# 64-wide attention: probabilities multiplied by inverted sums on GpSimd, three of eight transposed copies on VectorE, six probability buffers

## The chip, the cores and the metric

One core of one Trainium2 chip (trn2) runs the whole program. The metric is the time of one execution on the device in microseconds (us); the kernel before was timed in 3 runs. Engines are called as in the profile: PE (TensorE, matmul; PEld is its weight load), DVE (VectorE), ACT (ScalarE), POOL (GpSimd) and SP (SyncE, which here only issues transfers).

## What is computed

Four batch elements of 256 tokens by 256 columns, in fp32, go through four layers. Layers 0 and 3 (called x) are gated attention with 16 heads of width 64 over a 256x128 context, then a feed forward; layer 1 has causal attention with rotary positions (16 heads of width 16, called self), attention over the context (16 heads of width 8, called cross) and a gated feed forward; layer 2 (mem) attends to the context with one head. Cut to the attention of layers 0 and 3, the part that the change touches:

```python
sim  = jnp.einsum('bhid,bhjd->bhij', q, k)
sim  = jnp.where(media_mask[:, None, None, :], sim, neg_inf)
attn = jax.nn.softmax(sim, axis=-1)
out  = jnp.einsum('bhij,bhjd->bhid', attn, v)
x = x + jnp.tanh(attn_gate) * (out @ Wo)
```

## The kernel before

Two batch elements are in SBUF at a time (slots s = 0, 1), and a loop runs twice over pairs of them (`ITERS`). `schedule()` writes out one list of steps, and every engine walks its part of that list in the same order; semaphores tie the engines together. There is no planner: an engine never does a later step while an earlier one of its own waits.

An attention stage has 32 heads, 16 of each slot. A head goes through these steps:

- **scores** (PE, L605 for x, L627 for self, L635 for cross): two tiles of 128x256 into one of four PSUM banks. For x, two heads are issued together. Scores of head n wait until the bank of head n-4 has been read (by DVE for x and self, by ACT for cross).
- **masked** (DVE, L1161; L1167 for cross): adds the mask and finds the row maximum. Two `masked` buffers: head n waits for the exponential of head n-2.
- **probs** (ACT, L994): the exponential, for x with the row sums. It writes one of `PROBS` buffers, and waits until the transposes of the head that used the buffer before are done. For x and mem DVE then inverts the sums (L1180), and for x multiplies both probability tiles by them in place (L1189). self and cross leave that to the end: their value products also sum the probabilities, and DVE divides whole banks (L1206 to L1212).
- **probsT**: PE turns the probabilities through a matmul with the identity (L664: four 128x128 blocks, three for self) into one of three PSUM banks; a copy to SBUF follows, on ACT (L902), or on DVE (L1175) for the heads with n % 8 in (1, 4) in self and cross.
- **values**: for every four heads PE multiplies the turned probabilities by v (L701 for x, L709 for self, L715 for cross) into the one bank of this kind. Then DVE empties it: after every four heads for x (L1199, one copy), every eight heads for self and every sixteen for cross (reciprocal L1206 and products). The next value products wait for that.

The heads are skewed in the list. At step i of a stage stand scores of head i, probs of head i-1, probsT of head i-`LAG_T`, and when i-`LAG_O` closes a group of four, the values of that group:

```python
PROBS, PTS, SMALL, MASKED = 5, 8, 8, 2
MOVES, MOVED = 8, (1,4)
LAG_T, LAG_O = 4, 7
narrow = [PHASES[head_at[n][0]] in ("self", "cross") for n in range(len(head_at))]
by_dve = [narrow[n] and n % MOVES in MOVED for n in range(len(head_at))]
```

So the order of ACT is: exponential of head i-1, then the copy of head i-`LAG_T`. The order of DVE at one step is: masked of head i, inversion and multiplication of head i-1, its probsT copy if it has one, the emptying of the value bank. POOL has little to do: the roots of the norms (L1038), and two memsets per slot (L1042, L1043) after the last value products of that slot in the first x stage of an iteration, so the first pair falls into the middle of that stage.

Below, the two x stages of an iteration are called phase 0 and phase 4. In the first iteration their scores start at 49.3 and 433.2 us.

Of the kernel before, what the change touches and what calls it, by code (L numbers as in the profile page):

```python
# [53 lines left out]
PROBS, PTS, SMALL, MASKED = 5, 8, 8, 2  # L54
MOVES, MOVED = 8, (1,4)
LAG_T, LAG_O = 4, 7
# [3 lines left out]
def schedule():  # L60
# [19 lines left out]
    def attention(phase, heads, filler=()):  # L80
# [3 lines left out]
        for i in range(len(items) + LAG_O):  # L84
# [119 lines left out]
NO_BANK = {"stats", "norm", "rotary", "ksplit", "qsplit", "probs", "fuse", "out_rest", "ff2_rest"}  # L204
# [19 lines left out]
def fused_layers(  # L224
# [34 lines left out]
    with ExitStack() as ctx:  # L259
# [53 lines left out]
        for s in range(SLOTS):  # L313
# [60 lines left out]
        def sem(name):  # L374
# [6 lines left out]
        probs_ready = sem("probs_ready")  # L381
        values_done = sem("values_done")
# [17 lines left out]
            *filled, *drained, negmax_ready, exp_ready, probs_ready, values_done, h_ready, var_ready,  # L400
# [64 lines left out]
        narrow = [PHASES[head_at[n][0]] in ("self", "cross") for n in range(len(head_at))]  # L465

        by_dve = [narrow[n] and n % MOVES in MOVED for n in range(len(head_at))]

        def divided_no(n):

            return n + 1 - sum(narrow[:n + 1])
# [96 lines left out]
        def _(pe):  # L568
# [77 lines left out]
            def probs_transposed(phase, s, hd):  # L646
                key, n = ("probsT", phase, s, hd), head_no(phase, s, hd)
                wait_free(pe, key)
                if narrow[n]:

                    pe.wait_ge(exp_ready, n + 1)
                else:

                    pe.wait_ge(probs_ready, divided_no(n))
# [245 lines left out]
        def _(act):  # L900
# [17 lines left out]
            with act.Fori(0, ITERS) as it:  # L918
                for step in vector_order:
# [56 lines left out]
                    elif kind == "probs":  # L976
# [7 lines left out]
                        if n >= SMALL and not narrow[n] and not narrow[n - SMALL]:  # L984

                            act.wait_ge(probs_ready, divided_no(n - SMALL))
                        for t in range(TT):
# [3 lines left out]
                            else:  # L991
                                scores, sign = bank_of(key)[:, t * T:t * T + cols], 1.0
                            summed = {} if narrow[n] else {"accum_out": sums[:, n % SMALL, t:t + 1]}
                            last = nc.scalar.activation(probs[:, n % PROBS, t, 0:cols], scores, ACT.Exp,  # L994
                                                        bias=negmax[:, n % SMALL, t:t + 1], scale=sign, **summed)
# [17 lines left out]
        def _(pool):  # L1013
# [35 lines left out]
        def _(dve):  # L1049
# [47 lines left out]
            with dve.Fori(0, ITERS) as it:  # L1097
# [8 lines left out]
                for step in vector_order:  # L1106
# [63 lines left out]
                    elif kind == "probsT" and by_dve[head_no(phase, s, i)]:  # L1170
                        n, cols = head_no(phase, s, i), 3 * P if what == "self" else 2 * T

                        dve.wait_ge(values_done, readers_no(n - PTS))
                        wait_filled(dve, step)
                        copy(probsT[:, n % PTS, 0:cols], bank_of(step)[:, 0:cols]).then_inc(drained[unit[step][0]], 1)  # L1175
                    elif kind == "probs" and not narrow[head_no(phase, s, i)]:
# [3 lines left out]
                        recip = nc.vector.reciprocal(rsum[:, n % SMALL, :], sums[:, n % SMALL, :])  # L1180
                        if what == "mem":

                            recip.then_inc(probs_ready, 1)
                            continue
                        then(recip)
                        for t in range(TT):
                            cols = (t + 1) * P if what == "self" else T
                            p_t = probs[:, n % PROBS, t, 0:cols]
                            last = ts(p_t, p_t, rsum[:, n % SMALL, t:t + 1], None, ALU.mult)  # L1189
                        last.then_inc(probs_ready, 1)  # L1190
                    elif kind == "values":
# [8 lines left out]
                        elif what in ("self", "cross"):  # L1200

                            rsums, divided = h[s][:, 0, :], h[s][:, 1, :]
# [4 lines left out]
                            if what == "self":  # L1207
                                then(tt(divided, O[:, 0:T], rsums, ALU.mult))
                                for e in range(2):
                                    last = tt(hT[s][:, e, i // 2, :], divided, expert[:, s, e, :], ALU.mult)  # L1210
# [173 lines left out]
```

## Time and profile before

| | |
|---|---|
| time, median of 3 runs | 1053.43 us (1052.74 to 1056.79) |
| span of the profiled execution | 1056.3 us, 16567 instructions |
| what lies around its span | not given apart; the longest run is 0.5 us above the span |
| busy share of PE, PEld, DVE, ACT, POOL | 92%, 68%, 50%, 48%, 4% |
| chain that ended last, by engine | PE 63%, DVE 23%, issue 7%, ACT 5%, POOL 1% |
| same chain, lines of the attention | L1161 8%, L664 6%, L1189 5%, L715 3%, L635 3%, L994 2%, L701 2% |
| mean granted clock of TensorE | 0.963 |

How to read it: the shares are means over stages that have different limits. The granted clock is 1.00 when TensorE runs at 2.4 GHz and 0.50 at 1.2 GHz. The span of the profiled execution is 2.9 us longer than the median run, so differences are worked out inside the trace and put on the median. In a timeline a row is one instruction or several alike in a row (xcount), from its start to the end of the last; PE's matmuls overlap, so the distance from start to start tells its pace. The idle time in square brackets stands before the row's first instruction.

### The profile page before, as it was taken

To read this page: it belongs to the slowest core of one execution; us is meant where nothing else is said; L and a number is where in the kernel's file an instruction comes from. 1 tells how busy PE (TensorE), PEld (TensorE's weight loads), DVE (VectorE), ACT (ScalarE), POOL (GpSimd) and SP (SyncE) were. 2 spreads that over 40 slices of the span, in tenths; PEclk is the share of its full clock that TensorE was granted. 3 is DMA by queue.
4 is the path that set the end of the run, shared out by engine and by line. 5 is a ranking of instruction groups with operands and counts; after the bars stand their busy time and mean duration, and the time that the engine had idled before them with its cause. 6 is when DMAs were issued, how large, how long until landed. Compare 5 with 4: busy or idle time off the path is not lost.

```text
span 1056.3 us, 16567 instructions
## 1 busy us (share of the span) xinstructions
PE 968.7 (92%) x5840; PEld 722.4 (68%) x5840; DVE 523.5 (50%) x1861; ACT 503.1 (48%) x1310; POOL 37.3 (4%) x56
## 2 busy tenths in 40 slices
PE   4998999998989999899979989999889899898998
PEld 3765886566658776667856658766666687676676
DVE  2198246576554214594122963466755431148920
ACT  2597213664651024793335962157467210449921
POOL 3000100000000001000000010000000000010000
PEclk9999999697999999999989999998979999999999
DMA  7210313000000020000322003310000000200022
GB/s 238 99 54 2 113 35 133 1 2 1 1 1 1 1 80 1 1 1 2 120 65 81 2 1 120 113 48 2 2 1 2 2 1 0 80 1 1 2 75 75
DMA packets 25398, 41.14 MB, mean 39 GB/s; under 512 B 2496, under 2 KB 18960, under 8 KB 25312
## 3 DMA queue, kind: packets, MB, share of 16 engines
q1 hardware_dynamic: 22656, 33.25, 9.3%
q0 software_dynamic: 912, 3.51, 1.0%
q10 hardware_dynamic: 1744, 3.28, 0.9%
q8 instruction: 50, 0.82, 0.3%
q14 instruction: 36, 0.29, 0.1%
HBM read 38.98 MB, written 1.05 MB: 38 GB/s over the span
## 4 chain that ended last, share of the span: by engine, by line
PE 63%; DVE 23%; issue 7%; ACT 5%; ACTq 1%; POOL 1%; DMA 0%; SPq 0%; DVEq 0%; POOLq 0%
PE bank L726 33%; PE bank L742 10%; DVE masked L1161 8%; PE bank L664 6%; DVE probs L1189 5%; PE bank L715 3%; PE bank L635 3%; PE bank L751 3%; ACT probs L994 2%; PE bank L701 2%; DVE qT L1199 1%; DVE h L1206 1%; PE bank L709 1%; PE bank L627 1%; DVE rsum L1180 1%
## 5 line engine op out<-in xcount | busy, mean ns | idle before, releaser
L994 ACT ACTIVATE probs<-masked,negmax 128x256 f32<-128x256 f32 (+1 forms) x384 | 176.4, 483 | 28.6 <-DVE negmax L1161 28.5
L664 PE MATMUL bank<-ident,probs 128*128 128x128 f32 x976 | 166.7, 299 | 20.4 <-DVE probs L1189 14.5
L664 PEld LDWEIGHTS bank<-ident,probs 128*128 128x128 f32 x976 | 109.1, 147 | 74.4 <-issue 54.7
L902 ACT ACTIVATE probsT<-bank 128x512 f32<-128x512 f32 (+1 forms) x228 | 127.8, 566 | 49.2 <-PE bank L664 48.8
L1161 DVE CUSTOM_DVE_ANT_0 masked<-bank,media 128x256 f32<-128x256 f32 x256 | 97.2, 419 | 64.2 <-PE bank L605 64.2
L726 PE MATMUL bank<-hT,w_gu 128*128 128x256 f32 (+1 forms) x384 | 84.7, 381 | 3.5 <-DVE hT L1143 3.5
L1189 DVE TENSOR_SCALAR probs<-probs,rsum 128x256 f32<-128x256 f32 x256 | 80.9, 358 | 4.6
L726 PEld LDWEIGHTS bank<-hT,w_gu 128*128 128x128 f32 (+1 forms) x384 | 68.0, 179 | 19.1 <-DVE hT L1143 4.0
L605 PE MATMUL bank<-kT,qT 64*128 64x256 f32 x512 | 71.5, 399 | 5.2 <-DVE negmax L1161 4.2
L701 PE MATMUL bank<-probsT,v 128*64 128x256 f32 x512 | 65.4, 400 | 3.4 <-ACT probsT L902 3.4
L1167 DVE TENSOR_REDUCE negmax<-bank 128x2 f32<-128x512 f32 x68 | 45.8, 688 | 45.6 <-PE bank L635 38.1
L1229 DVE SCALAR_TENSOR_TENSOR x<-bank,gates,x 128x512 f32<-128x512 f32 x16 | 12.0, 751 | 113.0 <-PE bank L742 112.9
L726 PE MATMUL bank<-hT,w_q 128*128 128x256 f32 x256 | 57.2, 382 | 5.2 <-ACT hT L935 5.2
L605 PEld LDWEIGHTS bank<-kT,qT 64*128 64x128 f32 x512 | 47.1, 186 | 19.2 <-DVE negmax L1161 15.8
L935 ACT ACTIVATE hT<-bank,gains 128x256 f32<-128x256 f32 x40 | 19.6, 543 | 85.2 <-PE bank L751 85.2
L994 ACT ACTIVATE probs<-bank,negmax 128x256 f32<-128x256 f32 x136 | 56.1, 495 | 4.9 <-DVE negmax L1167 4.8
L726 PEld LDWEIGHTS bank<-hT,w_q 128*128 128x128 f32 x256 | 48.1, 190 | 14.0 <-ACT hT L935 7.8
L742 PE MATMUL bank<-w_o,qT 128*128 128x256 f32 x256 | 57.0, 381 | 0.0
L726 PE MATMUL bank<-hT,w 128*128 128x256 f32 x256 | 56.9, 379 | 0.0
L742 PE MATMUL bank<-w,g_act 128*128 128x256 f32 x256 | 56.2, 379 | 0.0
L742 PEld LDWEIGHTS bank<-w_o,qT 128*128 128x128 f32 x256 | 48.1, 190 | 7.6 <-issue 1.5
L1161 DVE CUSTOM_DVE_ANT_0 masked<-bank,causal 128x128 f32<-128x128 f32 (+1 forms) x128 | 40.2, 355 | 26.2 <-PE bank L627 16.3
(149 smaller groups left out, 1371.2 us busy)
## 6 DMA issues: line engine op xcount, KB each, us to landing
w<-L_W SPq DMA_DIRECT2D x8, 1024.0 KB, 6.5
w_kv<-L_Wkv SPq DMA_DIRECT2D x8, 512.0 KB, 4.7
w_q<-L_Wq SPq DMA_DIRECT2D x4, 1024.0 KB, 7.5
w_o<-L_Wo SPq DMA_DIRECT2D x4, 1024.0 KB, 9.9
w_gu<-L_v_gate SPq DMA_DIRECT2D x2, 688.0 KB, 4.3
w_gu<-L_l_gate SPq DMA_DIRECT2D x2, 688.0 KB, 5.7
w_gu<-L_v_up SPq DMA_DIRECT2D x2, 688.0 KB, 6.9
w_gu<-L_l_up SPq DMA_DIRECT2D x2, 688.0 KB, 8.1
```

What stands on the lines that cost most here:

```text
L605: last = mm(bank_of(key)[:, wide(t)], qT[s][r, hd // 2, tok(t)], kT[s][r, hd // 2, :], start=True, stop=True, tile_position=(XD * a, 0))
L635: last = mm(S[:, t, :], qc[s][r, j, t * P:(t + 1) * P], kc[s][r, j, :], start=True, stop=True, tile_position=(32 * (head % 4), 0))
L664: last = tr(PT[:, at:at + P], probs[:, n % PROBS, t, k * P:(k + 1) * P], ident[:, :])
L701: last = mm(O[XD * (a % 2):XD * (a % 2) + XD, T * (a // 2):T * (a // 2) + T], v[s][:, k, hd * XD:(hd + 1) * XD], pt[:, k * T:(k + 1) * T], ...
L715: last = mm(O[32 * a:32 * a + 32, at:at + T], columns, pt[:, k * T:(k + 1) * T], start=first and at == 0, stop=final and at == T, tile_pos ...
L726: last = mm(bank_of(key)[0:rows, cols], stationary, moving, start=(n == 0), stop=(n == len(terms) - 1))
L742: last = mm(bank_of(key)[:, wide(t)], tiles[:, k, tok(t)], weights, start=(n == 0), stop=(n == len(terms) - 1))
L902: return nc.scalar.activation(dst, src, ACT.Copy, scale=scale)
L994: last = nc.scalar.activation(probs[:, n % PROBS, t, 0:cols], scores, ACT.Exp, bias=negmax[:, n % SMALL, t:t + 1], scale=sign, **summed)
L1161: last = nc.vector.tensor_tensor_reduce(out=masked[:, n % MASKED, t, 0:cols], in0=bank_of(step)[:, t * T:t * T + cols], in1=mask, scale=1. ...
L1167: nc.vector.tensor_reduce(negmax[:, n % SMALL, :], bank_of(step)[:, :].rearrange("p (t k) -> p t k", t=TT), AX_X, ALU.max, negate=True).th ...
L1189: last = ts(p_t, p_t, rsum[:, n % SMALL, t:t + 1], None, ALU.mult)
```

## The change

The multiplication of the x probabilities moves from DVE to POOL as a step of its own, `divide`, one step after probs (`LAG_D` = 2). DVE keeps the inversion, which now goes with the divide step and signals POOL through a new semaphore, `sums_inverted`. PE's transposes of x wait for POOL. `MOVED` becomes a table by kind of attention: in x three of eight heads' probsT copies go from ACT to DVE; self and cross keep theirs. `PROBS` goes from 5 to 6 and `LAG_T` from 4 to 5, the latter for all kinds of attention, while `LAG_O` stays 7. To make room, `vmem` is laid over the end of a region that is used in other phases. The rest of the diff renames things and counts semaphores.

```diff
-PROBS, PTS, SMALL, MASKED = 5, 8, 8, 2
-MOVES, MOVED = 8, (1,4)
-LAG_T, LAG_O = 4, 7
+PROBS, PTS, SMALL, MASKED = 6, 8, 8, 2
+MOVED = {"x": (1, 4, 6), "self": (1, 4), "cross": (1, 4)}
+LAG_D, LAG_T, LAG_O = 2, 5, 7
...
                 step("probs", *items[i - 1])
+            if 0 <= i - LAG_D < len(items):
+                step("divide", *items[i - LAG_D])
             if 0 <= i - LAG_T < len(items):
                 step("probsT", *items[i - LAG_T])
...
-            vmem.append(place(f"vmem{s}", [P, TT, D]))
             big = region(24 * KB)
+            vmem.append(place(f"vmem{s}", [P, TT, D], at=big + 22 * KB))
...
-        by_dve = [narrow[n] and n % MOVES in MOVED for n in range(len(head_at))]
+        by_dve = [n % 8 in MOVED.get(what_at[n], ()) for n in range(len(head_at))]
+        divided = [what_at[n] in ("x",) for n in range(len(head_at))]
+        summed = [divided[n] or what_at[n] == "mem" for n in range(len(head_at))]
...
+                    elif kind == "divide" and divided[head_no(phase, s, i)]:
+                        n = head_no(phase, s, i)
+                        pool.wait_ge(sums_inverted, inverted_no(n))
+                        for t in range(TT):
+                            cols = (t + 1) * P if PHASES[phase] == "self" else T
+                            p_t = probs[:, n % PROBS, t, 0:cols]
+                            last = nc.gpsimd.tensor_scalar(p_t, p_t, rsum[:, n % SMALL, t:t + 1], None, ALU.mult)
+                        last.then_inc(probs_ready, 1)
...
-                    elif kind == "probs" and not narrow[head_no(phase, s, i)]:
+                    elif kind == "divide" and summed[head_no(phase, s, i)]:
                         n = head_no(phase, s, i)
                         dve.wait_ge(exp_ready, n + 1)
-                        recip = nc.vector.reciprocal(rsum[:, n % SMALL, :], sums[:, n % SMALL, :])
...
-                        for t in range(TT):
-                            cols = (t + 1) * P if what == "self" else T
-                            p_t = probs[:, n % PROBS, t, 0:cols]
-                            last = ts(p_t, p_t, rsum[:, n % SMALL, t:t + 1], None, ALU.mult)
-                        last.then_inc(probs_ready, 1)
+                        if n >= SMALL and divided[n - SMALL]:
+                            dve.wait_ge(probs_ready, divided_no(n - SMALL))
+                        nc.vector.reciprocal(rsum[:, n % SMALL, :], sums[:, n % SMALL, :]).then_inc(sums_inverted, 1)
```

DVE in phase 0, one head in the middle of the first slot. The first two pairs of rows are its masked step (`masked`, `negmax`); before, the inversion and the multiplication of one head follow:

```order
L1161 ISA masked_112,negmax_115<-bank2,media_74 128x256
L1161 ISA negmax_115 128x1
L1161 ISA masked_112,negmax_115<-bank2,media_74 128x256
L1161 ISA negmax_115 128x1
L1180 RECIPROCAL rsum_117<-sums_116 128x2
L1189 TENSOR_SCALAR probs_113<-probs_113,rsum_117 128x256 x2
```

Now, at one of the steps that have both a probsT copy and a full value bank (`qT0`):

```order
L1185 ISA masked_112,negmax_115<-bank2,media_74 128x256
L1185 ISA negmax_115 128x1
L1185 ISA masked_112,negmax_115<-bank2,media_74 128x256
L1185 ISA negmax_115 128x1
L1208 RECIPROCAL rsum_117<-sums_116 128x2
L1200 COPY probsT_114<-bank4 128x512
L1217 COPY qT0_82<-bank7 128x512
```

The two TENSOR_SCALAR of each head are gone from DVE, and a copy of a probsT bank has come in for three heads of eight.

POOL over one iteration, between its first two roots and its last two:

```order
L1053 TENSOR_TENSOR rstd<-ms,half 128x2 x2
L1061 TENSOR_SCALAR probs<-probs,rsum 128x256 x42
L1066 MEMSET vc_91 128x1024
L1067 MEMSET vs_90 128x1024
L1061 TENSOR_SCALAR probs<-probs,rsum 128x256 x22
L1066 MEMSET vc_109 128x1024
L1067 MEMSET vs_108 128x1024
L1053 TENSOR_TENSOR rstd<-ms,half 128x2 x12
L1061 TENSOR_SCALAR probs<-probs,rsum 128x256 x64
L1053 TENSOR_TENSOR rstd<-ms,half 128x2 x2
```

The 128 multiplications of an iteration are in POOL's order now, and the memsets of the first slot stand between those of heads 20 and 21 of phase 0.

ACT at the end of the self stage, from the exponential of head 30 on (two rows to an exponential; `probsT` rows are copies, of heads 27, 29, 30 and 31). Before:

```order
L994 ACTIVATE probs_113<-masked_112,negmax_115 128x128
L994 ACTIVATE probs_113<-masked_112,negmax_115 128x256
L902 ACTIVATE probsT_114<-bank6 128x384
L994 ACTIVATE probs_113<-masked_112,negmax_115 128x128
L994 ACTIVATE probs_113<-masked_112,negmax_115 128x256
L902 ACTIVATE probsT_114<-bank5 128x384
L902 ACTIVATE probsT_114<-bank6 128x384
L902 ACTIVATE probsT_114<-bank4 128x384
```

Now, again from the exponential of head 30 on (copies of heads 26, 27, 29, 30, 31):

```order
L1009 ACTIVATE probs_113<-masked_112,negmax_115 128x128
L1009 ACTIVATE probs_113<-masked_112,negmax_115 128x256
L917 ACTIVATE probsT_114<-bank5 128x384
L1009 ACTIVATE probs_113<-masked_112,negmax_115 128x128
L1009 ACTIVATE probs_113<-masked_112,negmax_115 128x256
L917 ACTIVATE probsT_114<-bank6 128x384
L917 ACTIVATE probsT_114<-bank5 128x384
L917 ACTIVATE probsT_114<-bank6 128x384
L917 ACTIVATE probsT_114<-bank4 128x384
```

The copy of head 27, the last of its group of four, stood ahead of the exponential of head 31 and stands behind it now. The same holds in x, self and cross for the last head of every group of four: its copy is now behind the exponential of the head four later, which stood behind that copy before.

## Rows read from the trace of the kernel before

**Rows 1.** Busy time by stretch: us, PE, PEld, DVE, ACT, POOL, PEclk, DMA share, GB/s
```profile
62.70:94.50 31.80, 30.93 (x237) 20.59 (x236) 31.12 (x143) 29.44 (x101) 1.99 (x2) 1.00 0.01 2
94.50:107.90 13.40, 10.83 (x74) 6.56 (x72) 7.11 (x31) 7.93 (x24) 0.00 (x0) 0.87 0.00 0
446.70:477.50 30.80, 30.68 (x237) 20.62 (x236) 30.12 (x143) 29.41 (x101) 0.00 (x0) 1.00 0.01 2
477.50:489.30 11.80, 9.23 (x75) 5.97 (x73) 7.13 (x31) 7.95 (x24) 0.00 (x0) 1.00 0.01 3
190.00:207.00 17.00, 17.00 (x103) 10.45 (x102) 7.50 (x41) 10.74 (x29) 0.00 (x0) 0.50 0.01 2
210.70:220.80 10.10, 10.10 (x105) 6.77 (x104) 8.72 (x39) 7.92 (x22) 0.00 (x0) 1.00 0.01 2
```

**Rows 2.** Timeline of PE, phase 4, four heads: start us, us, engine, line, instruction
```profile
453.10 1.95 PE L701 MATMUL bank<-probsT,v 128*64 128x256 f32 x16
454.97 0.66 PE L664 MATMUL bank<-ident,probs 128*128 128x128 f32 x4
455.56 1.14 PE L605 MATMUL bank<-kT,qT 64*128 64x256 f32 x8
456.63 1.09 PE L664 MATMUL bank<-ident,probs 128*128 128x128 f32 x8
457.70 1.13 PE L605 MATMUL bank<-kT,qT 64*128 64x256 f32 x8
458.76 0.66 PE L664 MATMUL bank<-ident,probs 128*128 128x128 f32 x4
```

**Rows 3.** Timeline of DVE, phase 0: one head, the next, the emptying of a value bank
```profile
67.96 0.42 DVE L1161 CUSTOM_DVE_ANT_0 masked<-bank,media 128x256 f32<-128x256 f32 x1
...
68.65 0.16 DVE L1180 RECIPROCAL rsum<-sums 128x2 f32<-128x2 f32 x1
...
69.38 0.42 DVE L1161 CUSTOM_DVE_ANT_0 masked<-bank,media 128x256 f32<-128x256 f32 x1
...
72.20 0.69 DVE L1199 COPY qT<-bank 128x512 f32<-128x512 f32 x1
```

**Rows 4.** Costliest groups of the page: the exponential of x and self (ACT)
```profile
L994 ACT ACTIVATE probs<-masked,negmax 128x256 f32<-128x256 f32 (+1 forms) x384 | 176.4, 483 | 28.6 <-DVE negmax L1161 28.5
```

**Rows 5.** Groups by form: instructions of POOL, and the multiplication on DVE
```profile
L1038 POOL TENSOR_TENSOR rstd<-ms,half 128x2 f32<-128x2 f32 x32 | 22.1, 689 | 817.4 <-DVE ms L1090 566.2 <-DVE ms L1093 250.9 <-POOL half L1030 0.3
...
L1042 POOL MEMSET vc<- 128x1024 f32 x4 | 3.8, 951 | 153.2 <-PE bank L701 153.2
...
L1030 POOL MEMSET half<- 128x2 f32 x1 | 0.1, 118 | 0.0
...
L1189 DVE TENSOR_SCALAR probs<-probs,rsum 128x256 f32<-128x256 f32 x256 | 80.9, 358 | 4.6
```

**Rows 6.** Timeline of phase 0, its start
```profile
49.26 2.00 PE L605 MATMUL bank<-kT,qT 64*128 64x256 f32 x16
...
52.36 0.17 DVE L1180 RECIPROCAL rsum<-sums 128x2 f32<-128x2 f32 x1 [0.47 <-ACT probs L994]
...
53.33 0.63 PE L664 MATMUL bank<-ident,probs 128*128 128x128 f32 x4 [0.20 <-DVE probs L1189]
...
62.73 1.95 PE L701 MATMUL bank<-probsT,v 128*64 128x256 f32 x16
```

**Rows 7.** Timeline of DVE, phase 0, beside POOL's memsets
```profile
84.17 1.60 DVE L1189 TENSOR_SCALAR probs<-probs,rsum 128x256 f32<-128x256 f32 x2
```

**Rows 8.** Timeline of the self stage, around an emptying of the value bank
```profile
217.38 1.76 DVE L1206 RECIPROCAL h<-bank 128x256 f32<-128x256 f32 x1
...
218.30 0.49 ACT L902 ACTIVATE probsT<-bank 128x384 f32<-128x384 f32 x1
...
220.83 0.66 PE L709 MATMUL bank<-probsT,vs 128*32 128x256 f32 x8
...
220.98 1.49 ACT L994 ACTIVATE probs<-masked,negmax 128x128 f32<-128x128 f32 x4 [2.19 <-DVE negmax L1161]
```

More of the change, by code:

```diff
@@ L381, in fused_layers @@
         probs_ready = sem("probs_ready")
+        sums_inverted = sem("sums_inverted")
         values_done = sem("values_done")
@@ L461, in fused_layers, with inverted_no @@
         head_at = by_no()
-        narrow = [PHASES[head_at[n][0]] in ("self", "cross") for n in range(len(head_at))]
-        by_dve = [narrow[n] and n % MOVES in MOVED for n in range(len(head_at))]
+        what_at = [PHASES[head_at[n][0]] for n in range(len(head_at))]
+        by_dve = [n % 8 in MOVED.get(what_at[n], ()) for n in range(len(head_at))]
+        divided = [what_at[n] in ("x",) for n in range(len(head_at))]
+        summed = [divided[n] or what_at[n] == "mem" for n in range(len(head_at))]
         def divided_no(n):
-            return n + 1 - sum(narrow[:n + 1])
+            return sum(divided[:n + 1])
+        def inverted_no(n):
+            return sum(summed[:n + 1])
         def readers_no(n):
@@ L648, in probs_transposed @@
                 wait_free(pe, key)
-                if narrow[n]:
+                if divided[n]:
+                    pe.wait_ge(probs_ready, divided_no(n))
+                else:
                     pe.wait_ge(exp_ready, n + 1)
-                else:
-                    pe.wait_ge(probs_ready, divided_no(n))
                 PT = bank_of(key)
@@ L983, in _ @@
                             wait_filled(act, ("probsT", *head_at[n - PROBS]))
-                        if n >= SMALL and not narrow[n] and not narrow[n - SMALL]:
-                            act.wait_ge(probs_ready, divided_no(n - SMALL))
+                        if n >= SMALL and summed[n] and summed[n - SMALL]:
+                            act.wait_ge(sums_inverted, inverted_no(n - SMALL))
                         for t in range(TT):
@@ L992, in _ @@
                                 scores, sign = bank_of(key)[:, t * T:t * T + cols], 1.0
-                            summed = {} if narrow[n] else {"accum_out": sums[:, n % SMALL, t:t + 1]}
+                            total = {"accum_out": sums[:, n % SMALL, t:t + 1]} if summed[n] else {}
                             last = nc.scalar.activation(probs[:, n % PROBS, t, 0:cols], scores, ACT.Exp,
-                                                        bias=negmax[:, n % SMALL, t:t + 1], scale=sign, **summed)
+                                                        bias=negmax[:, n % SMALL, t:t + 1], scale=sign, **total)
                         last.then_inc(exp_ready, 1)
@@ L1200, in _ @@
                         elif what in ("self", "cross"):
-                            rsums, divided = h[s][:, 0, :], h[s][:, 1, :]
+                            rsums, ratio = h[s][:, 0, :], h[s][:, 1, :]
                             if what == "self" and i // 2:
@@ L1207, in _ @@
                             if what == "self":
-                                then(tt(divided, O[:, 0:T], rsums, ALU.mult))
+                                then(tt(ratio, O[:, 0:T], rsums, ALU.mult))
                                 for e in range(2):
-                                    last = tt(hT[s][:, e, i // 2, :], divided, expert[:, s, e, :], ALU.mult)
+                                    last = tt(hT[s][:, e, i // 2, :], ratio, expert[:, s, e, :], ALU.mult)
                             else:
@@ L1214, in _ @@
                             n = head_no(phase, s, 0)
-                            dve.wait_ge(probs_ready, divided_no(n))
+                            dve.wait_ge(sums_inverted, inverted_no(n))
                             for t in range(TT):
```

11 lines of the change are left out of this document (4 added, 7 removed).

## The prediction, made before the changed kernel ran

> **What bounds the kernel now.** I read the stretches first, then the timelines of the stages that the change touches. In the middle of both x stages everything is nearly full: of 31.8 us PE is busy 30.9, DVE 31.1, ACT 29.4 [rows 1]. The chain of waits passes from PE to DVE and back there, so DVE alone looks like the bound. The reader should check that against PE's own pace. Four heads cost PE, from start to start and with no idle time noted, 1.87 (values), 0.59 (transposes of a head), 1.07 (scores of a pair), 1.07 (transposes of two heads), 1.06 (scores), and 0.59 again: 6.25 us [rows 2]. DVE needs 69.38 - 67.96 = 1.42 a head and the emptying of a value bank, 0.69 at most, each fourth [rows 3]: 4 x 1.42 + 0.6 = 6.3. PE and DVE are equal bounds in the middle. Taking work off DVE can gain only where PE waits now: at the start of a stage, at its end, and where something holds DVE up.
>
> self and cross run at PE's pace: in the self stage PE is busy for all of 10.10 us [rows 1], twice 5.05 for four heads. Nothing can be gained there by lookahead, but a new wait of PE costs its full length.
>
> **The price of POOL's multiplication.** No row shows it. The nearest below is a pure write: memset takes 118 ns for 2 elements and 951 for 1024 [rows 5], so 0.815 ns an element, and 0.33 us for 256. The nearest above is the root, 689 ns for 2 elements [rows 5]; with 254 more at 0.815 it is 0.90. A product with one scalar per row reads and writes one stream; it is nearer to the memset. I take a fixed part and two streams one after the other, 0.118 + 2 x 0.207 = 0.53, so 1.06 for a head's two tiles, under PE's 6.25 / 4 = 1.56. The ends 0.33 and 0.90 stay for the range. On the rows as they stand, VectorE takes 0.358 for the same tile [rows 5]. The Trainium skill, GPSIMD Engine Reference, section 8 (Key points), speaks against the move: VectorE does elementwise work about twice as fast as GpSimd. By it a tile would cost 0.72 and the sum would end 6 us higher; that case is a rival below.
>
> **Start of an x stage.** Now: scores start at 49.26, the first sums are there at 52.36, that is 3.10 later, the first transposes start at 53.33, the first values at 62.73, or 13.47 after the start [rows 6]. In between PE waits for DVE's products again and again. After: DVE masks head 2 first (0.69, from 67.96 to 68.65 [rows 3]), then inverts (0.17), POOL multiplies (1.06), and the hand-overs cost 0.24 (now 53.33 - 52.36 = 0.97 [rows 6], less the 69.38 - 68.65 = 0.73 that inversion and products take on DVE [rows 3]) and an estimated 0.10 for the one more. The first transposes start at 3.10 + 0.69 + 0.17 + 1.06 + 0.34 = 5.36, later than now. But six pairs of scores and six heads of transposes then follow at PE's pace [rows 2]: 0.59 + 5 x 1.07 + 0.59, values at 11.9. Before, a seventh head had been turned by then; with 1.07 - 0.59 = 0.48 for it the comparable point is 12.4. Gain 1.1. In the middle only some 0.2 is to be had, since PE is full.
>
> **Memsets.** Phase 0 takes 31.8 for the middle and phase 4 30.8 [rows 1]. The difference is one product pair on DVE of 1.60 us beside POOL's memset, against 0.73 - 0.17 = 0.56 for it elsewhere [rows 3, 7]. DVE has no such instruction any more there: gain 1.0, in phase 0. POOL itself now waits for the values of heads 12 to 15 and does two memsets (about 2 us) before head 21; its transposes are due 0.59 + 3 x 1.07 = 3.8 after those values, and 2.1 + 1.06 = 3.2 is enough.
>
> **End of an x stage.** From the transposes of head 25 to the output projection it takes 11.8 in phase 4, and 13.4 in phase 0, where the granted clock is 0.87, that is, part of it at 1.2 GHz instead of 2.4 [rows 1]. After: transposes 0.59, values 1.87, and then a chain runs beside PE: emptying of the bank 0.69, mask 0.69, exponential of head 31 two times 0.483 [rows 4], then the copy of head 27, which now stands behind it, at least 0.49 [rows 8] and for this longer tile an estimated 0.55, three hand-overs 0.3: 3.2. PE has 3 x 0.48 + 0.59 = 2.0 to do meanwhile and waits 1.2. Then values 1.87, transposes 1.07, the last copy 0.65, values 1.87. Sum 11.1, a gain of 0.7 in phase 4, and of 2.3 in phase 0 if the clock stays at 2.4 GHz (0.7 if it does not).
>
> x in all, per iteration: 1.1 + 0.2 + 1.0 + 2.3 in phase 0, 1.1 + 0.2 + 0.7 in phase 4, 6.6; twice, **13.2 us gained**.
>
> **self and cross.** LAG_T of 5 puts the copy of the last head of a group behind the exponential four heads later. In self that exponential waits, once in every eight heads, for DVE, which empties the value bank first: from 217.38 the exponential is held to 220.98. The copy used to slip in ahead, at 218.30, and the next values started at 220.83 [rows 8]. Now the copy comes after 220.98 + 0.75 (half of 1.49) and ends 0.49 later, at 222.2: PE, which is full, waits 1.4 us. That happens after the first, second and third emptying; at the last also two copies instead of one follow the values, 0.5 more. 3 x 1.4 + 0.5 = 4.7 per stage. In cross the bank is emptied once in mid stage and PE has more work per head; between nothing and self's 1.4 + 1.9 I take 1.2, nearer to nothing because of that work. Twice 4.7 + 1.2: **11.8 us lost**. The new starts of these stages cost nothing: PE does scores of head 5 in time in which it waits now. The sixth probability buffer only makes up for the longer lag. ACT's copies that DVE takes over (three of eight) lie off PE's path: ACT drops to about 1.3 a head.
>
> **Sum**: 13.2 - 11.8 = 1.4 us less. The span is 2.9 above the median run; put on the median, 1053.4 - 1.4, that is **1052**. About 0.5%, 5 us, is what a measurement of this kernel can tell from no change.
>
> **Rivals.**
> 1. *Slower: the new waits lower the clock.* From 190 to 207 us, after PE had waited at the start of the self stage, 103 matmuls took 17.0 us at a granted clock of 0.50; 105 of the same stage take 10.1 at 1.00 [rows 1]. Such a stretch costs 7. PE would get six waits of 1.4 in self. If in each iteration one of them brings such a stretch, 14 are lost and 3 won back (a slow PE hides the next wait): 1052 + 11 = 1063. It decides from two stretches on. For it: waits of this size stand ahead of the slow stretch in self and in phase 0's end. Against: the end of phase 4 has almost the same waits as phase 0's and keeps 1.00 [rows 1].
> 2. *Slower: POOL becomes the bound of x*, at the upper price (or because it and DVE hold each other up on every head). 1.8 a head: POOL starts 4.06 after the scores (3.10 + 0.69 + 0.17 + 0.10), head 31 is ready at 4.06 + 32 x 1.8 = 61.7, and with a hand-over, the copy and the values the stage takes 64.4, against 13.5 + 30.8 + 11.8 = 56.1 and 13.5 + 31.8 + 13.4 = 58.7 now. The x stages lose 14 per iteration instead of gaining 6.6: 1052 + 41 = 1093. It decides from 0.78 a tile. For it: the root's 689 ns; against: the memset's slope.
> 3. *No change, POOL at twice VectorE's price*: 1.43 a head is under PE's 1.56, but the start is lost. The fifth head after the first would be ready at 4.06 + 6 x 1.43 + 0.24 = 12.9, values at 13.5, and with the seventh head 14.0 against 13.47: 1.6 worse than forecast, four times: 1058. For it: the root on POOL costs 0.69 for two elements [rows 5]; against: the memset's slope. It is the case that the Trainium skill's page named above stands for; no row of this trace shows POOL reading and writing a tile.
> 4. *Faster: the slow stretch at the start of self goes*, because scores of head 5 now fill a part of the wait there. 7 per iteration, 1052 - 14 = 1038; 1045 if only one goes. For it: that wait shrinks by about 0.4; against: another wait, for the copy of head 0 that now stands behind the exponential of head 4, comes soon after.
>
> **How the numbers follow.** The forecast case 0.45, with its own range 1047 to 1058 (POOL at 0.33 to 0.7, cross 0 to 3.3, phase 0's clock at its end). Rival 1 0.20, rival 2 0.08, rival 3 0.10, rival 4 0.17. Faster by over 0.5% is below 1048.2: rival 4 and a fifth of the forecast's case, 0.25. Slower is above 1058.7: rival 1 but for its mild form, rival 2, a little of 3, 0.30. The rest is 0.45. The range 1041 to 1068 leaves out rival 2, the top of rival 1 and half of rival 4, 0.2.
>
> **What would show it.** Right: POOL's TENSOR_SCALAR at 0.4 to 0.7 us; the first values of an x stage about 12 us after its scores with no string of short waits before; the middle of both x stages near 30.6; DVE and ACT clearly under full there while PE stays full; in self, before every second values group, PE idle about 1.4 us for ACT's copy. Wrong: a middle of x that is shorter than 6.2 us per four heads (then PE's pace hid waits), self without those waits, POOL's tile over 0.78, or a granted clock of 0.50 in stretches that had 1.00.

## The result, and the profile of the changed kernel

The changed kernel took 1113.86 us (median of 4 runs, 1110.35 to 1116.86) against 1055.11 (1052.74 to 1057.28) before. The ratio on record, which need not be the quotient of the two medians, is 1.0546, with a 95% interval of 1.0516 to 1.0576. It is slower by 5%, far outside the range of the prediction. The profiled execution took 1115.3 us, with a span of 1113.2; its lines are those of the changed kernel.

From PE's timeline, each stage from its first scores to the first product of the output projection, in us, both iterations:

| stage | before | after | difference, both iterations |
|---|---|---|---|
| x, phase 0 | 58.65, 58.61 | 67.99, 69.07 | +19.8 |
| x, phase 4 | 56.05, 56.04 | 66.38, 66.38 | +20.7 |
| self | 50.66, 47.67 | 59.81, 55.26 | +16.7 |
| cross | 54.59, 54.58 | 54.49, 55.80 | +1.1 |

Together 58.3 us; the span grew by 1113.2 - 1056.3 = 56.9, so the rest of the program is 1.4 shorter. The page has the x part in three places: POOL's busy share, the chain that ended last, and the costliest group, which is now POOL's multiplication:

```profile
PE 984.0 (88%) x5840; PEld 726.1 (65%) x5840; DVE 481.3 (43%) x1653; ACT 486.5 (44%) x1262; POOL 267.5 (24%) x312
...
PE 62%; POOL 20%; DVE 7%; issue 4%; ACT 4%; ACTq 1%; DMA 1%; SPq 0%; POOLq 0%; DVEq 0%
...
L1061 POOL TENSOR_SCALAR probs<-probs,rsum 128x256 f32<-128x256 f32 x256 | 230.5, 923 | 79.5 <-DVE rsum L1208 79.5
```

One tile costs POOL 0.923 us, not 0.53. The busy time by stretch (columns as in [rows 1]; two x stages and the self stage between them, four groups of four heads in the middle of phase 4, ten us of self) shows who is full:

```profile
48.09:116.08 67.99, 54.37 (x386) 34.91 (x385) 38.77 (x179) 43.93 (x149) 59.40 (x66) 0.95 0.10 32
192.34:252.15 59.81, 52.03 (x417) 33.80 (x417) 32.64 (x148) 35.43 (x91) 0.00 (x0) 0.77 0.01 2
449.57:515.95 66.38, 55.51 (x386) 35.72 (x385) 38.51 (x179) 45.56 (x150) 57.60 (x64) 0.92 0.01 1
231.90:241.90 10.00, 10.00 (x72) 6.18 (x68) 3.98 (x22) 6.12 (x17) 0.00 (x0) 0.50 0.01 2
479.73:508.54 28.81, 23.67 (x178) 15.07 (x177) 17.30 (x80) 20.01 (x66) 28.81 (x33) 1.00 0.01 2
```

In the fifth row POOL is busy for all of 28.81 us and PE for 23.67; before, PE was full there and DVE nearly so [rows 1]. Four heads take 28.81 / 4 = 7.20, or 1.80 a head: POOL's two tiles at 0.90 from start to start. PE's timeline of four heads (against [rows 2]) has the same rows as before; most of the missing 0.95 us stands in one place, ahead of transposes that wait for POOL:

```profile
479.73 1.95 PE L716 MATMUL bank<-probsT,v 128*64 128x256 f32 x16
481.61 0.66 PE L679 MATMUL bank<-ident,probs 128*128 128x128 f32 x4
482.19 1.13 PE L620 MATMUL bank<-kT,qT 64*128 64x256 f32 x8
483.26 0.66 PE L679 MATMUL bank<-ident,probs 128*128 128x128 f32 x4
484.57 0.63 PE L679 MATMUL bank<-ident,probs 128*128 128x128 f32 x4 [0.65 <-POOL probs L1061]
485.13 1.13 PE L620 MATMUL bank<-kT,qT 64*128 64x256 f32 x8
486.37 0.63 PE L679 MATMUL bank<-ident,probs 128*128 128x128 f32 x4
486.93 1.30 PE L716 MATMUL bank<-probsT,v 128*64 128x256 f32 x10
```

POOL's own timeline in the middle of phase 0 shows it without a pause, the two memsets of the first slot in its way:

```profile
59.48 30.60 POOL L1061 TENSOR_SCALAR probs<-probs,rsum 128x256 f32<-128x256 f32 x34
90.03 0.94 POOL L1066 MEMSET vc<- 128x1024 f32 x1
90.92 0.94 POOL L1067 MEMSET vs<- 128x1024 f32 x1
91.85 4.52 POOL L1061 TENSOR_SCALAR probs<-probs,rsum 128x256 f32<-128x256 f32 x5
```

The memsets, which were to give 1.0 us to phase 0, now cost it 1.8, since POOL sets the pace.

The self stage has its own loss. The timeline around the second emptying of the value bank (it answers to [rows 8]), and the longer wait at the end of the stage:

```profile
226.47 1.76 DVE L1224 RECIPROCAL h<-bank 128x256 f32<-128x256 f32 x1 [0.64 <-PE bank L724]
...
230.07 0.80 ACT L1009 ACTIVATE probs<-masked,negmax 128x128 f32<-128x128 f32 x2 [2.19 <-DVE negmax L1185]
230.77 0.47 ACT L917 ACTIVATE probsT<-bank 128x384 f32<-128x384 f32 x1
...
231.38 0.66 PE L724 MATMUL bank<-probsT,vs 128*32 128x256 f32 x8 [1.40 <-ACT probsT L917]
...
247.54 0.66 PE L724 MATMUL bank<-probsT,vs 128*32 128x256 f32 x8 [2.95 <-ACT probsT L917]
```

DVE empties the bank from 226.47, the exponential is held to 230.07, the copy follows at 230.77, and PE waits 1.40: the chain of the prediction, to the digit. Behind that wait PE's granted clock falls to 0.50 for the ten us of the fourth row above, where 72 matmuls run instead of the 105 of [rows 1].

### The profile page after: what moved, and what is told of

It reads as the page before. It is cut to its first block, busy times and chain, and to the rows that moved or that the text cites. A ratio compares the mean times of both kernels' runs of the same rounds, so it can differ in the third digit from the quotient of the medians.

```text
span 1113.2 us, 16661 instructions
## 1 busy us (share of the span) xinstructions
PE 984.0 (88%) x5840; PEld 726.1 (65%) x5840; DVE 481.3 (43%) x1653; ACT 486.5 (44%) x1262; POOL 267.5 (24%) x312
## 3 DMA queue, kind: packets, MB, share of 16 engines
HBM read 38.98 MB, written 1.05 MB: 36 GB/s over the span
## 4 chain that ended last, share of the span: by engine, by line
PE 62%; POOL 20%; DVE 7%; issue 4%; ACT 4%; ACTq 1%; DMA 1%; SPq 0%; POOLq 0%; DVEq 0%
PE bank L741 31%; POOL probs L1061 19%; PE bank L757 9%; PE bank L679 6%; PE bank L730 3%; PE bank L724 3%; PE bank L766 2%; PE bank L650 2%; PE bank L716 2%; DVE h L1224 2%; PE bank L642 2%; ACT probs L1009 1%; ACT probsT L917 1%; DVE masked L1185 1%; PE bank L706 1%
## 5 line engine op out<-in xcount | busy, mean ns | idle before, releaser
L1061 POOL TENSOR_SCALAR probs<-probs,rsum 128x256 f32<-128x256 f32 x256 | 230.5, 923 | 79.5 <-DVE rsum L1208 79.5
L679 PE MATMUL bank<-ident,probs 128*128 128x128 f32 x976 | 171.5, 303 | 51.1 <-POOL probs L1061 43.4
L1053 POOL TENSOR_TENSOR rstd<-ms,half 128x2 f32<-128x2 f32 x32 | 22.2, 693 | 707.8 <-DVE ms L1114 583.1
L679 PEld LDWEIGHTS bank<-ident,probs 128*128 128x128 f32 x976 | 111.6, 150 | 111.5 <-issue 98.7
L917 ACT ACTIVATE probsT<-bank 128x512 f32<-128x512 f32 (+1 forms) x180 | 101.1, 566 | 111.1 <-PE bank L679 110.7
L716 PE MATMUL bank<-probsT,v 128*64 128x256 f32 x512 | 68.8, 415 | 3.6 <-DVE probsT L1200 1.9
L1200 DVE COPY probsT<-bank 128x512 f32<-128x512 f32 (+1 forms) x80 | 52.7, 659 | 13.8 <-PE bank L679 13.2
L741 PE MATMUL bank<-hT,w 128*128 128x256 f32 x256 | 56.9, 379 | 0.0
```

What stands on the lines that cost most here:

```text
L679: last = tr(PT[:, at:at + P], probs[:, n % PROBS, t, k * P:(k + 1) * P], ident[:, :])
L716: last = mm(O[XD * (a % 2):XD * (a % 2) + XD, T * (a // 2):T * (a // 2) + T], v[s][:, k, hd * XD:(hd + 1) * XD], pt[:, k * T:(k + 1) * T], ...
L741: last = mm(bank_of(key)[0:rows, cols], stationary, moving, start=(n == 0), stop=(n == len(terms) - 1))
L917: return nc.scalar.activation(dst, src, ACT.Copy, scale=scale)
L1061: last = nc.gpsimd.tensor_scalar(p_t, p_t, rsum[:, n % SMALL, t:t + 1], None, ALU.mult)
```

## Experiments

Their times stand beside runs of the kernel before on the same chip (medians 1055.5 to 1058.0). Stage lengths are read as in the table above; x is given in the order phase 0, phase 4, phase 0, phase 4.

### Taking the losses apart: the lag, and who multiplies

```diff
 # e1_lag4_narrow
-LAG_D, LAG_T, LAG_O = 2, 5, 7
+LAG_D, LAG_O = 2, 7
+LAG_T = {"x": 5, "self": 4, "cross": 4, "mem": 4}
```

> The changed kernel, with the lag of the transposes back at 4 for self, cross and mem; x keeps 5. Theory (three separate losses: POOL's pace in x, some 40 us; PE's waits for the late copies in self; stretches at half clock behind those waits): the self stages go back from 59.8 and 55.3 us to about 50.7 and 47.7, the waits of PE for ACT's copy ahead of the values of self (12.9 us in 8) go, x stays at 66 to 69. Total about 1114 - 17 = 1097. Rival (the half clock of self comes from what x leaves behind, not from the waits in self): only the waits of about 8 us less 3 that were there before go, the half-clock stretches stay, total about 1105 to 1109.

Measured: 1097.19 us, ratio 1.038 (1.0329 to 1.0432). self 50.66 and 47.68, cross 54.59 twice, as before to 0.01 us; x 69.0, 67.4, 68.0, 67.5. PE's group of the self values in the changed kernel and in this run (the last part of a row is the idle time before it):

```profile
L724 PE MATMUL bank<-probsT,vs 128*32 128x256 f32 x128 | 13.0, 471 | 12.9 <-ACT probsT L917 12.9
...
L726 PE MATMUL bank<-probsT,vs 128*32 128x256 f32 x128 | 11.9, 436 | 3.6 <-DVE hT L1230 2.1 <-ACT probsT L919 1.5
```

The 12.9 us of waits for ACT's copy are back at 3.6, as before the change. So the whole loss of self and cross is the longer lag. The rival falls: the half clock of self does not come from x, which ran here as in the changed kernel.

```diff
 # e2_dve_mult
-MOVED = {"x": (1, 4, 6), "self": (1, 4), "cross": (1, 4)}
+MOVED = {"x": (), "self": (1, 4), "cross": (1, 4)}
...
-                            last = nc.gpsimd.tensor_scalar(p_t, p_t, rsum[:, n % SMALL, t:t + 1], None, ALU.mult)
+                                last = ts(p_t, p_t, rsum[:, n % SMALL, t:t + 1], None, ALU.mult)
```

> The changed kernel, with the multiplication of x back on DVE (in the divide step, behind the inversion) and all x copies back on ACT; the lags of 2, 5 and 7 and six probability buffers stay. Theory (x is bound by POOL's pace of 1.80 us a head): the x stages go back to about 58 and 56 us, self stays at 60 and 55, total about 1114 - 41 = 1073. Rival (the longer lags or the extra step make x long, whoever multiplies): x stays above 64 us, total above 1100.

Measured: 1072.59, ratio 1.0135 (1.0079 to 1.0191). x 58.5, 56.1, 58.6, 56.1, the lengths of before; self 55.2 and 58.2. The 40 us of x hang on POOL's multiplication: the copies, which this run moves too, cannot be the cause, since e3 below keeps them on DVE and has x at 54.5. And with DVE multiplying the longer lag gains nothing in x. DVE's hold-up of [rows 7] is back, beside POOL's memset:

```profile
82.16 0.95 POOL L1073 MEMSET vc<- 128x1024 f32 x1 [52.92 <-PE bank L723]
...
82.70 1.60 DVE L1221 TENSOR_SCALAR probs<-probs,rsum 128x256 f32<-128x256 f32 x2
```

### What POOL's price is made of

```diff
 # e3_half_cols
-                            cols = (t + 1) * P if PHASES[phase] == "self" else T
+                            cols = P
```

> The changed kernel, but POOL multiplies only the first 128 of the 256 columns of each probability tile; the division of the other half is left out. This measures how POOL's price is made up. If it goes by the element, as the slope of the memset would have it (0.118 us fixed): 0.52 us a tile instead of 0.92, 1.04 a head, PE's pace of 1.56 rules x again, x at 55 to 57 us, total about 1070. If most of it is fixed (as the root's 0.69 for two elements would have it): 0.80 a tile, 1.6 a head, x at about 59 to 60 us, total about 1083. If POOL's time is not what binds x: no change, 1114.

Measured: 1064.47, ratio 1.0082 (1.0056 to 1.0108). The multiplication by form, and the middle of phase 4:

```profile
L1061 POOL TENSOR_SCALAR probs<-probs,rsum 128x128 f32<-128x128 f32 x256 | 149.6, 602 | 111.0 <-DVE rsum L1208 110.3
```

```profile
451.16:475.97 24.81, 24.81 (x193) 16.52 (x192) 18.79 (x91) 21.31 (x75) 18.73 (x33) 1.00 0.01 2
```

0.602 us for 128 columns and 0.923 for 256. A straight line through these two gives (0.923 - 0.602) / 128 = 2.5 ns a column and 0.28 us fixed. Neither expectation had the price (0.52 or 0.80). The column costs three times the memset's 0.815 ns [rows 5], and the fixed part is far below the root's 0.69. At 1.2 a head POOL binds nothing: PE is full, x takes 54.5, 54.7, 54.5, 54.6, and the first transposes and values come 5.5 and 12.4 after the scores. self still has the loss (55.2, 59.1).

### Where the wait of self comes from

```diff
 # e8_last_copy_dve
-MOVED = {"x": (1, 4, 6), "self": (1, 4), "cross": (1, 4)}
+MOVED = {"x": (1, 4, 6), "self": (3, 7), "cross": (3, 7)}
 # e9_lag_o8
-LAG_D, LAG_T, LAG_O = 2, 5, 7
+LAG_D, LAG_T, LAG_O = 2, 5, 8
```

> The changed kernel, lags as they are, but in self and cross DVE takes the copies of heads 3 and 7 of every eight instead of 1 and 4, so that the last copy of a group no longer stands behind an exponential on ACT. Theory (PE's waits in self come from that copy's place in ACT's order, and the half clock from those waits): the waits for ACT's copy ahead of the values of self go, self returns to 48 to 52 us, total about 1097 to 1100. Rival (the longer lag itself is what costs in self): self stays at 55 to 60 us, total about 1114.

Measured: 1108.25, ratio 1.0488 (1.045 to 1.0525); self 54.0 twice. A miss: PE's waits did not go, they changed their name (10.9 us in 8 for DVE's copy, instead of 12.9 for ACT's). DVE's timeline shows that the copy stands on DVE behind the very emptying and masks that held up the exponential on ACT:

```profile
211.07 1.76 DVE L1224 RECIPROCAL h<-bank 128x256 f32<-128x256 f32 x1 [1.24 <-PE bank L724]
...
212.86 0.42 DVE L1226 TENSOR_TENSOR h<-bank,h 128x256 f32<-128x256 f32 x1
...
213.32 0.76 DVE L1228 TENSOR_TENSOR hT<-h,expert 128x256 f32<-128x256 f32 x2
...
215.11 0.55 DVE L1200 COPY probsT<-bank 128x384 f32<-128x384 f32 x1
...
215.81 1.11 PE L724 MATMUL bank<-probsT,vs 128*32 128x256 f32 x8 [1.22 <-DVE probsT L1200]
```

> The changed kernel with one number changed: the value products of a group come 8 steps after the scores of its last head instead of 7, so that three steps lie again between a head's transposes and its group's values, as before the change, where two lie now. Theory (as the copy is late on either engine, what costs in self is the distance from the transposes to the values, which the lag of 5 cut from 3 steps to 2): PE's waits for copies ahead of the values of self go, self back to 48 to 52 us, x at 66 to 70 as in the changed kernel; total 1096 to 1104. Rival (the late exponential itself is the cause, and one step of distance does not cover it): self stays at 54 to 60 us, total 1108 to 1116.

Measured: 1108.50, ratio 1.052 (1.0478 to 1.0563). self 47.9 and 48.9, with PE's waits back at 3.7 us: what costs there is the distance between a head's transposes and its group's values, two steps instead of three. The total is the rival's nevertheless, because x grew (70.2, 68.5, 71.2, 68.5): with POOL setting the pace, values one step later start 17.5 after the scores instead of 15.7 to 16.3.

### Sharing the work between DVE and POOL

```diff
 # e4_every_other (with e1's lags; two x copies on DVE)
+POOLED = (1, 3, 5, 7)      # heads n % 8 that POOL multiplies, DVE the others
 # e10_tile_each (with e1's lags; one x copy on DVE)
-                        for t in range(TT):
+                        for t in range(1, TT):
...
                         nc.vector.reciprocal(rsum[:, n % SMALL, :], sums[:, n % SMALL, :]).then_inc(sums_inverted, 1)
+                        if divided[n]:
+                            dve.wait_ge(sums_inverted, inverted_no(n))
+                            p_t = probs[:, n % PROBS, 0, :]
+                            ts(p_t, p_t, rsum[:, n % SMALL, 0:1], None, ALU.mult).then_inc(half_by_dve, 1)
...
-                    elif kind == "values" and phase == 0 and i == 3:
+                    elif kind == "values" and phase == 0 and i == 3 and s == 1:
 # and there the memsets of both slots
 # e12_tile_each_no_copy: e10 with "x": () in MOVED
```

> Every other head of x is multiplied on POOL, the rest on DVE behind the inversion; two of eight copies of x on DVE instead of three; lag of the transposes 4 in self, cross and mem, 5 in x. Theory: POOL then has 1.80 for two heads, 0.90 a head, DVE 0.86 + 0.28 + 0.17 + 0.15 = 1.46 a head, both under PE's 1.56: x at PE's pace, 55 to 57 us a stage, self as before the change; total 1043 to 1055. Rival (whenever POOL reads and writes beside it, DVE is held up, so that the one's gain is the other's loss): DVE's masked step and products get longer than 0.42 and 0.36 beside POOL's instructions, x above 60 us, total above 1065.

Measured: 1062.36, ratio 1.007 (1.004 to 1.0099); x 58.7, 58.5, 58.7, 58.5, self 47.7 twice. The rival had the mechanism, if not its full size. The group of DVE's products by form, then the timeline of one pair of them and of POOL at that time:

```profile
L1223 DVE TENSOR_SCALAR probs<-probs,rsum 128x256 f32<-128x256 f32 x128 | 54.4, 465 | 2.3
```

```profile
471.56 1.82 POOL L1070 TENSOR_SCALAR probs<-probs,rsum 128x256 f32<-128x256 f32 x2 [1.40 <-DVE rsum L1217]
...
472.54 0.99 DVE L1223 TENSOR_SCALAR probs<-probs,rsum 128x256 f32<-128x256 f32 x2
```

DVE's tile takes 465 ns instead of 358 [rows 5] (a pair up to 0.99 instead of 0.61), while its masks stay at 413. A head that POOL takes is also ready only after 1.82 us on POOL. In the middle four heads take 6.20 to 6.40. At the end of phase 4 the last two value groups lie 5.55 apart, 3.37 before; how much of that is POOL's lateness and how much the granted clock, 0.82 from 480.5 to 490.0, was not taken apart.

> A version meant to beat both kernels: of each head of x DVE multiplies the first probability tile and POOL the second; one x copy of eight on DVE; lag of the transposes 4 in self, cross and mem, 5 in x; POOL's memsets of both slots stand behind the last value products of the first x stage. Theory (POOL at 0.92 a head and DVE at about 0.69 + 0.17 + 0.36 + 0.09 + 0.15 = 1.46 are both under PE's 1.56): middle of x at 6.2 us for four heads, start about 0.5 us better and the memset's 1.0 won, x at 55 to 57.5 us; total 1044 to 1054. Rival (DVE's products and POOL's hold each other up, as where every other head went to POOL, DVE's tile 0.47 instead of 0.36 and POOL's 0.94): DVE then needs 1.57, the middle of x stays at 6.25 and the total within 0.5% of before.

Measured: 1047.95 (10 runs), ratio 0.9934 (0.9917 to 0.9951): 0.7% faster than the kernel before, with the interval clear of 1, and faster than the changed one. (The profiled run was the fastest of the ten, 1044.61.) x 54.6, 54.4, 54.5, 54.4, self 48.9 and 46.2. The middle of phase 4, and the groups of the two halves of the multiplication:

```profile
445.98:470.78 24.80, 24.80 (x193) 16.52 (x192) 22.24 (x104) 23.51 (x81) 17.57 (x17) 1.00 0.01 2
```

```profile
L1217 DVE TENSOR_SCALAR probs<-probs,rsum 128x256 f32<-128x256 f32 x128 | 45.6, 356 | 4.6
...
L1064 POOL TENSOR_SCALAR probs<-probs,rsum 128x256 f32<-128x256 f32 x128 | 137.4, 1075 | 123.7 <-DVE rsum L1213 119.3
```

The hold-up is still there but has changed sides: both tiles become free at the same inversion, DVE's starts first (356 ns, as alone) and POOL pays with 1075 ns instead of 923, where it has room: 17.57 us of 24.80. That POOL starts each of these tiles from idle explains little of it: in e4, where it also stood idle between heads, its mean was 939.

> The kernel that gives each engine one tile of every head, with all x copies on ACT instead of one of eight on DVE. This asks again what copies on DVE are worth, now that PE's pace in x is 6.20 us for four heads and ACT has 23.5 us of work in 24.8. Theory (the copies lie off PE's path): two more copies of 0.57 in that stretch make 24.6, still under 24.8; middle of x unchanged, x within 0.5 us of 54.5, total 1044 to 1050. Rival (ACT becomes the bound): four heads take 6.3 us or more, x 55.5 us or more, total above 1051.

Measured: 1047.51, ratio 0.9901 (0.9876 to 0.9925); four heads at 6.20, x 54.6, 55.5, 54.5, 54.6. The stage at 55.5 lost its 1 us ahead of its first values, 13.4 after the scores instead of 12.4 to 12.5, at a mean granted clock of 0.87. The copies on DVE are worth nothing that shows.

```diff
 # e11_dve_late_memset: e2 with e1's lags, memsets as in e10
```

> The kernel before as nearly as it goes in the form of the changed one: all products of x on DVE, all x copies on ACT, lag of the transposes 4 in self, cross and mem; x alone has the lag of 5 and six probability buffers, and the memsets of POOL stand behind the stage instead of in its middle. Theory (POOL's memset holds DVE's product up by 1.0 us; the lag of 5 gains nothing in x while DVE multiplies): phase 0 loses its step of 7.2 us among those of 6.25, x at 57.5 and 56 us; total about 2 us under the kernel before, so the same within 0.5%. Rival (the 7.2 us step has another cause than the memset): the step stays in phase 0.

Measured: 1053.44, ratio 0.9989 (0.996 to 1.0019). The step of 7.2 us in phase 0 is gone (6.20 to 6.25 throughout), so the memset was its cause. Of the 2 us little is kept: x 56.1, 57.7, 57.7, 57.7, where phase 4 took 56.05 before. In this run its end ran partly at half clock:

```profile
477.60:485.50 7.90, 7.00 (x42) 4.69 (x43) 1.54 (x4) 1.93 (x4) 0.00 (x0) 0.78 0.01 3
```

### Another way to halve the multiplication

```diff
 # e5_diag_pool (with e1's lags); e6_diag_dve: made by DVE; e7: e5 with all x copies on ACT
-                            last = nc.gpsimd.tensor_scalar(p_t, p_t, rsum[:, n % SMALL, t:t + 1], None, ALU.mult)
+                            last = nc.gpsimd.tensor_scalar(d_t, ident[:, :], rsum[:, n % SMALL, t:t + 1], None, ALU.mult)
...
-                        last = tr(PT[:, at:at + P], probs_block, ident[:, :])
+                        last = mm(PT[:, at:at + P], probs_block, d_t, start=True, stop=True)
```

> A version meant to beat both kernels. The probabilities of x are not multiplied at all: PE turns them against a diagonal matrix of inverted sums instead of the identity, and POOL makes that matrix, two instructions of 128x128 a head; lag of the transposes 4 in self, cross and mem, 5 in x; three x copies of eight on DVE. Theory (POOL's price goes by the element, 0.60 us for 128 columns; below PE's 1.56 a head it binds nothing): x as with half columns, 54.5 us a stage, self and cross as before the change; total 1055 less 4 x 2.7, about 1044. Rival (PE takes longer for a product with the diagonal than for a transposition with the identity): transposes above 0.59 us a head, x above 57 us, total above 1055.

Measured: 1103.60, ratio 1.0455 (1.0414 to 1.0495); x 68.2, 69.9, 68.2, 69.9. The rival. Four heads in PE's timeline, from the transposes behind one value group on (against [rows 2]):

```profile
455.41 1.16 PE L685 MATMUL bank<-diag,probs 128*128 128x128 f32 x8
456.50 1.13 PE L624 MATMUL bank<-kT,qT 64*128 64x256 f32 x8
457.56 2.05 PE L685 MATMUL bank<-diag,probs 128*128 128x128 f32 x16
459.55 1.13 PE L624 MATMUL bank<-kT,qT 64*128 64x256 f32 x8
```

A head's four products are eight instructions here, against four for its transpositions with the identity: 1.09 us from start to start instead of 0.59. 32 heads at 0.5 more are 16 us, on an engine that was full; against the 54.5 and 54.7 of e3 the stage is 13.7 to 15.4 longer.

> The same diagonal matrix, made by DVE right behind the inversion, with two x copies of eight on DVE and POOL as idle as before the change. Theory (once the multiplication is half as wide, DVE has room for it and the engine does not matter): DVE needs some 0.69 + 0.17 + 0.40 + 0.17 + 0.15 = 1.58 a head at most, near PE's 1.56; x 55 to 57 us, the memset still holds DVE up for 1 us in phase 0; total 1045 to 1052. Rival (DVE needs POOL's help even so): middle of x above 6.4 us for four heads, total above 1055.

Measured: 1097.70, ratio 1.0397 (1.0357 to 1.0437), x 67.1 to 67.4: the same loss on PE, so the run tells nothing of DVE's room.

> The first of these kernels with all x copies on ACT. This asks what the three copies on DVE are worth. Theory of the prediction (ACT's copies lie off PE's path): ACT then needs 0.97 + 0.65 = 1.62 a head at most, about PE's 1.56; within 3 us of the kernel with the copies on DVE. Rival (the moved copies are what lets x run at PE's pace): the middle of x takes over 6.3 us for four heads instead of 6.20, total 5 us or more above.

Measured: 1101.69, ratio 1.0444 (1.0398 to 1.049). Within 3 us, but with PE at 8.16 us for four heads no copy could have shown; e12 gave the answer.

## Why the prediction was wrong

**The failed step** is "The price of POOL's multiplication". It took 0.53 us a tile, between ends of 0.33 and 0.90; it is 0.92. I called the product "nearer to the memset", a pure write, and doubled the memset's slope; a column costs three times that slope and the fixed part is 0.28 instead of 0.118. Of POOL's rows in [rows 5] only the root reads anything, and it stood at 0.69 for two elements: the one row of that kind went into the upper end and not into the price. So POOL's pace, 1.80 a head, lies above PE's 1.56, where the prediction had 1.06 below it. The Trainium skill, GPSIMD Engine Reference, section 8 (Key points), puts VectorE at about twice GpSimd's speed for elementwise work; in these runs it is 923 / 358 = 2.6 times, so the 0.72 by the page was too low as well.

**Rival 2 came true** with the chain that it named. POOL started 52.26 - 48.09 = 4.17 after the scores (4.06 in the prediction), went on at 1.80 a head, and the stage took 66.4 to 69.1 where the rival said 64.4. What it left out are the memsets, now on the path, and the end of the stage, where the granted clock was 0.88 in the mean from 501.32 to 515.95. Its 0.08 was far too little for a case that began at 0.78, inside the bounds of a price that no row showed.

**The gain of x came near in its sum, once POOL's price is low enough, but not in all its parts.** With POOL under PE's pace (e3 and e10) the start, the memset and the end give 58.65 + 56.05 - 54.48 - 54.65 = 5.6 us per iteration in e3 and 5.8 in e10, against 6.6, and phase 0 is no longer than phase 4. First transposes and values come 5.5 and 12.4 after the scores, against 5.36 and 11.9. The start still gains the 1.1 that was forecast, by luck: the values came 0.5 late, and the 0.48 for the seventh head, taken off at the start, is paid at the end as well. The stretches of 11.8 and 13.4 in [rows 1] begin with the transposes of head 26, not 25 (transposes of six heads follow, of seven in e3), while the 11.1 set against them has those of head 25 too. The end gained nothing in phase 4, where 0.7 was forecast: 11.8 in e3 as before. PE waited 1.46 for POOL's product of head 29 there and not 1.2 for the copy of head 27, so four heads of transposes took 3.55 us instead of 3.2, and the last transposes with their copy 2.03 instead of 1.72. In phase 0 the end gained 1.7 of the 2.3.

**self and cross**: right in mechanism, and the waits in size. PE's idle time ahead of the self values went from 3.6 to 12.9 us, 4.65 per stage (4.7 predicted), in cross from 1.7 to 3.8, 1.05 per stage (1.2). e1 and e9 show that the lag is the cause. But the stages of self lost 16.7, not 9.3, and those of cross 1.1 in all, not 2.4.

**Rival 1** is the other 7.4: half-clock stretches behind the new waits, as at 231.90. The busy time of PE shows it (the two self stages before, then the second one of the changed kernel; the first stands in the result):

```profile
184.17:234.83 50.66, 47.44 (x418) 31.08 (x417) 32.45 (x148) 34.79 (x91) 0.00 (x0) 0.83 0.01 2
706.81:754.48 47.67, 44.44 (x418) 29.58 (x417) 32.34 (x148) 34.49 (x91) 0.00 (x0) 0.89 0.01 2
744.92:800.18 55.26, 47.23 (x418) 31.32 (x417) 32.46 (x148) 34.87 (x91) 0.00 (x0) 0.85 0.00 1
```

For the same matmuls PE is busy for 52.03 + 47.23 us instead of 47.44 + 44.44, 7.4 more, at a lower granted clock (0.77 and 0.85 instead of 0.83 and 0.89); the rest of the 16.7 is idle time. The rival was kept apart from the forecast's case, and from rival 2, as if only one of them could happen; they add up.

**Rival 3's** price was too low; **rival 4** did not come: self still has its half-clock stretch near the start. **The copies**: at no cost and of no use, as said (e12).

## What to carry to other kernels

Before work is moved to an engine that was idle, its price must come from a row in which that engine reads and writes a tile; where there is none, the next stage's pace gives the price from which the move loses, and that case gets its weight from how much of the open range lies beyond it. Split a step between two engines (here one tile each) rather than move it whole: each stays under the pace that binds, and there is room for a wrong price (in e10 POOL is busy for 17.57 us of 24.80). A lookahead lengthened on one side of a buffer shortens the distance on its other side, for every stage that shares the number.

## What the runs showed of the hardware

- DVE's products and POOL's instructions take longer beside each other, and the later one pays: beside POOL's memset a pair on DVE took 1.60 us instead of 0.61 (e2, as in [rows 7]), beside POOL's products up to 0.99 (e4), and where DVE came first POOL's tile took 1.075 instead of 0.923 (e10). DVE's masks stayed at 0.41 to 0.42 in all of them. The Trainium skill, SBUF — State Buffer, section "SBUF: two separate sides", has such a rule: GpSimd and a VectorE instruction that runs in a two-port mode or has two inputs in SBUF share a pair of ports as an exclusive lock, and whichever starts first keeps it for its whole instruction. The traces agree for the products in so far as the later one pays; but the mean delay per tile that they show is 0.11 on DVE in e4 and 0.15 on POOL in e10, not a whole instruction each time.
- A transposition with the identity and a product with another 128x128 matrix of the same type differ by nearly a factor of two on PE: 0.59 and 1.09 us for a head's four.
- A single wait of 1.40 us of a full PE stood ahead of ten us at a granted clock of 0.50; after waits of 1.32 and 2.95 us in the same stage it stayed at 1.00 (219.76 to 231.38 and 247.54 to 252.15). What decides between them no run here shows.
